# Folding the weights beside the last normalised tiles, the attention bias added by VectorE, and row scores three tiles later

## What was changed

Seven things move.

- The bias is no longer a row that matmuls add to the values. It is made once, broadcast to 128 rows (`bias_rows`, nine matmuls for each half), copied to `beff_bc`, and VectorE adds it to the rows of x (`add_bias`): tiles 0 to 7 beside value tiles 4 to 11, tiles 8 to 15 behind attention tiles 4 to 11.
- The fold starts behind the fourth shell product, before the last norms and the projections; its steps come in halves of four summands. Feature products 2 and 3 go behind value tiles 0 and 3.
- The norms use psA and psB in place of psF, and VectorE and ScalarE take each one step later.
- Row scores stand three value tiles later (tiles 3 to 14 in place of 0 to 11), and the maxima and some key scores follow.
- ScalarE moves each folded pair one place earlier in its order.
- W_out and W_v are requested earlier, between the pieces of x.
- The casts of w13, 7168 columns of 8192, are issued as they were.

```diff
@@ gpsimd_program
-        for t0, t1 in X_PIECES[:-2]:
+        for t0, t1 in X_PIECES[:5]:
             e.wait_ge(landed(f"x{t0}"), 16)
         e.dma_start(out=wo_t..., in_=W["woT"]...)
         for q in range(4):
+            t0, t1 = X_PIECES[5 + q]
+            if q % 2 == 0:
+                e.wait_ge(landed(f"x{t0}"), 16)
             e.dma_start(out=wv_nat[:, q * 2048:(q + 1) * 2048], ...)
-        for t0, t1 in X_PIECES[-2:]:
-            e.wait_ge(landed(f"x{t0}"), 16)
+        e.wait_ge(landed(f"x{X_PIECES[6][0]}"), 16)
+        e.wait_ge(landed(f"x{X_PIECES[8][0]}"), 16)
@@ score order
     def rows_beside(tt):
-        c, r = divmod(tt, 4)
+        c, r = divmod(tt - 3, 4)
...
+    MAX_BESIDE = {7: 0, 8: 1, 12: 2}
     def keys_beside(tt):
-        c, r = divmod(tt, 4)
-        return [(c - 1, c * r + i) for i in range(c)]
+        first = [(0, tt - 7)] if 7 <= tt < 11 else []
+        second = [(1, 2 * (tt - 8) + i) for i in range(2)] if 8 <= tt < 12 else []
+        third = [(2, 3 * (tt - 12) + i) for i in range(3)] if tt >= 12 else []
+        return first + second + third
@@ tensor_program
+        def bias_rows(half):
+            bank = pair("b", 0)[half]
...
+            at = half * 512
+            group(bank[:, :], [(ones1[0:1, :], bout_row[:, at:at + 512])], final=False)
+            group(bank[:, :], [(bv_col[:, m:m + 1].broadcast_to([128, 128]),
+                                wo_t[:, m * 1024 + at: m * 1024 + at + 512]) for m in range(8)],
+                  first=False).then_inc(*pe.tick("beff", half))
@@ order of TensorE, before
-        proj(0)
-        proj(1)
-        fold(0)
-        fold(1)
-        proj(2)
-        fold(2)
-        phi(0)
-        fold(3)
-        proj(3)
-        phi(1)
-        fold(4)
-        fold(5)
-        phi(2)
-        fold(6)
-        fold(7)
-        group2(pc[0:1, :], pd[0:1, :], [bv_col[:, m:m + 1] for m in range(8)], ...)
-        phi(3)
@@ and after
+        for s in range(NTT):
...
+            if s == NTT - 2:
+                bias_rows(0)
+        shell_charge(3)
+        bias_rows(1)
+        fold(0, 0)
+        norms(3)
         proj(0)
+        fold(0, 1)
         proj(1)
+        fold(1, 0)
+        fold(1, 1)
+        fold(2, 0)
+        fold(2, 1)
         proj(2)
+        fold(3, 0)
+        fold(3, 1)
+        proj(3)
+        fold(4, 0)
+        fold(4, 1)
         phi(0)
+        fold(5, 0)
+        fold(5, 1)
+        fold(6, 0)
+        fold(6, 1)
+        phi(1)
+        fold(7, 0)
+        fold(7, 1)
@@ values
-            e.matmul(pc[:, :], ones1[0:1, :], brow0[0:1, 0:512], start=False, stop=True)
-            e.matmul(pd[:, :], ones1[0:1, :], brow0[0:1, 512:1024], start=False, stop=True)
...
         for tt in range(12):
             values(tt)
+            if tt == 0:
+                phi(2)
+            if tt == 3:
+                phi(3)
@@ vector_program
+        def add_bias(tt):
+            xs = xres[:, tt * D:(tt + 1) * D]
+            e.tensor_tensor(xs, xs, beff_bc, ALU.add).then_inc(*dve.tick("xbias", tt))
...
         for tt in range(12):
             row_maxima(tt)
             if tt == 3:
+                features(3)
+            if tt >= 4:
+                add_bias(tt - 4)
+            if tt == 6:
                 maxima(0)
-            if tt == 4:
+            if tt == 7:
                 maxima(1)
-            if tt == 8:
+            if tt == 10:
                 maxima(2)
-        maxima(3)
         for qi in range(NTT):
+            if qi < 3:
+                row_maxima(12 + qi)
+            if qi == 2:
+                maxima(3)
             attended(qi)
+            if 4 <= qi < 12:
+                add_bias(qi + 4)
```

More of the change, by code:

```diff
@@ L224, in program @@
     b2all = xg[1]
-    brow0 = pPT[0:1, 0:1024]
     lnT_3d = [fmA[:, c * 4096:(c + 1) * 4096].rearrange("p (d t) -> p d t", t=512) for c in range(4)]
@@ L298, in wvo @@
         return fmB[:, 12288 + dc * 1024: 13312 + dc * 1024] if dc < 4 else warena[:, 12288 + dc * 1024: 13312 + dc * 1024]
+    beff_bc = hbuf[:, 7168:8192]
     def vpp(kt):
@@ L318, in program @@
     pair_turn = {}
-    for key in ([("w", i) for i in range(8)] + [("b", 0)] + [("v", i) for i in range(12)]
+    for key in ([("b", 0)] + [("w", i) for i in range(8)] + [("v", i) for i in range(12)]
                 + [k for i in range(4) for k in (("v", 12 + i), ("p", i))] + [("p", i) for i in range(4, NTT)]):
@@ L348, in program @@
                 score_turn[("r",) + rows[dc // 2]] = len(score_turn)
-            if dc == 1 and tt >= 4 and tt % 4 == 0:
-                score_turn["m", tt // 4 - 1, 0] = len(score_turn)
+            if dc == 1 and tt in MAX_BESIDE:
+                score_turn["m", MAX_BESIDE[tt], 0] = len(score_turn)
             if dc % 2 == 1 and 0 <= dc // 2 - 4 + len(keys) < len(keys):
@@ L569, in ln_transpose, with shell_charge, norms @@
                        idbf).then_inc(*pe.tick("lntr", ln, tt))
[L572 to L592, removed]
+        def shell_charge(c):
+            e.wait_ge(*act.of("lnev", 1, 4 * c + 3))
+            if c == 0:
+                e.wait_ge(*dve.of("ev_sq"))
+            if c >= 2:
+                e.wait_ge(*dve.of("n2m", c - 2))
+            group((psA, psB)[c % 2][:, :], [(wsq[:, dc * 128:(dc + 1) * 128], lnT(dc, c * 512, (c + 1) * 512))
+                                            for dc in range(NDC)]).then_inc(*pe.tick("shq", c))
+        def norms(c):
+            e.wait_ge(*act.of("sqr", c))
+            group((psA, psB)[c % 2][0:64, :], [(ones_f[0:64, :], kbuf[c % 2][0:64, :])]).then_inc(*pe.tick("n2", c))
+        def bias_rows(half):
+            bank = pair("b", 0)[half]
+            if half == 0:
+                e.wait_ge(landed("woT"), 16)
+                e.wait_ge(landed("bo"), 16)
+                e.wait_ge(*dve.of("ev_small"))
+            at = half * 512
[3 more added lines that the diff above has]
+                  first=False).then_inc(*pe.tick("beff", half))
         def proj(c):
@@ L597, in proj @@
             if c < 2:
-                e.wait_ge(*act.of("evac", 2 + c))
+                e.wait_ge(*dve.of("n2m", 2 + c))
             else:
@@ L610, in phi, with fold @@
                   ).then_inc(*pe.tick("phi", c))
-        def fold(dc):
+        def fold(dc, half):
             pc, pd = pair("w", dc)
[L614 to L625, removed]
+            if half == 0:
+                if dc % 2 == 0:
+                    e.wait_ge(landed(f"wv{dc // 2}"), 16)
+                if dc == 1:
+                    e.wait_ge(*dve.of("beff1"))
+                if dc >= 2:
+                    e.wait_ge(*pair_freed("w", dc))
+            ms = range(half * 4, half * 4 + 4)
+            m = group2(pc[:, :], pd[:, :],
+                       [wv_nat[:, dc // 2 * 2048 + m * 256 + dc % 2 * 128: dc // 2 * 2048 + m * 256 + dc % 2 * 128 + 128]
+                        for m in ms],
+                       [wo_t[:, m * 1024: m * 1024 + 512] for m in ms],
+                       [wo_t[:, m * 1024 + 512:(m + 1) * 1024] for m in ms], first=half == 0, final=half == 1)
+            if half == 1:
+                m.then_inc(*pe.tick("wvo", dc))
@@ L627, in tensor_program @@
+        e.wait_ge(*pool.of("idbf"))
+        for s in range(NTT):
+            if s >= 2:
+                e.wait_ge(*act.of("lnev", 1, s - 2))
+            ln_transpose(1, s)
+            if s % 4 == 1 and 5 <= s:
+                shell_charge((s - 5) // 4)
+            if s % 4 == 3 and 7 <= s:
+                norms((s - 7) // 4)
+            if s == NTT - 2:
[4 more added lines that the diff above has]
+        norms(3)
         proj(0)
+        fold(0, 1)
@@ L628, in tensor_program @@
         proj(1)
-        fold(0)
-        fold(1)
+        fold(1, 0)
+        fold(1, 1)
+        fold(2, 0)
+        fold(2, 1)
         proj(2)
-        fold(2)
+        fold(3, 0)
[3 more added lines that the diff above has]
+        fold(4, 1)
         phi(0)
-        fold(3)
-        proj(3)
+        fold(5, 0)
+        fold(5, 1)
+        fold(6, 0)
+        fold(6, 1)
         phi(1)
-        fold(4)
-        fold(5)
-        phi(2)
-        fold(6)
-        fold(7)
-        pc, pd = pair("b", 0)
@@ L689, in values @@
                 e.wait_ge(*act.of("wvev1", 7))
+            if tt == 3:
                 e.wait_ge(landed("cmask"), 16)
             for dc in range(NDC):
-                e.matmul(pc[:, :], lnT(dc, tt * 128, (tt + 1) * 128), wvo(dc)[:, 0:512], start=dc == 0, stop=False)
-                e.matmul(pd[:, :], lnT(dc, tt * 128, (tt + 1) * 128), wvo(dc)[:, 512:1024], start=dc == 0, stop=False)
+                e.matmul(pc[:, :], lnT(dc, tt * 128, (tt + 1) * 128), wvo(dc)[:, 0:512],
+                         start=dc == 0, stop=dc == NDC - 1)
+                m = e.matmul(pd[:, :], lnT(dc, tt * 128, (tt + 1) * 128), wvo(dc)[:, 512:1024],
+                             start=dc == 0, stop=dc == NDC - 1)
+                if dc == NDC - 1:
+                    m.then_inc(*pe.tick("vp", tt))
```

(52 more changed lines are left out.)

## What the kernel has to compute

```python
h = layernorm(x)
q = tanh(h @ W_charge.T + b_charge)[..., 0]
phi_c = mags * q[..., None] ** arange(5)
shell = h @ W_shell.T + b_shell
shell = shell / max(norm(shell), 1e-12)
proj = shell @ omega.T + rff_bias
phi_s = concat([cos(proj), sin(proj)]) * rff_scale
phi = (phi_c x phi_s, 320 wide) @ W_combine.T          # 64 features
attn = softmax(causal(phi @ phi.T * decay / temp))
x = x + ((attn @ (h @ W_v.T + b_v)) @ W_out.T + b_out)
h = layernorm(x)
x = x + sum over the top 2 of 16 experts: gate * mlp_e(h)
      + shared_mlp(h)
```

## Baseline

| | before |
|---|---|
| median of 3 runs | 865.95 us (860.65 to 886.28) |
| profiled execution, its own time | 859.03 us |
| its span, slowest core | 857.4 us |
| spans of the eight cores | 838.3 to 857.4 us |
| TensorE busy | 734.9 us (86%) |
| VectorE busy | 375.5 us (44%) |
| ScalarE busy | 250.3 us (29%) |
| granted clock, mean of the slowest core | 0.957 |
| chain that ended last: TensorE / DMA / VectorE | 58% / 25% / 8% |

### One profiled run, no edit

The page is one execution under the profiler, slowest core; times in us unless marked ns, Lnnn a source line. Parts: engine busy times, 40 slices in busy tenths (PEclk is TensorE's granted clock), DMA queues, the critical chain, the costliest instruction groups (busy, mean ns, idle before and its releaser), DMA issues.

```text
span 857.4 us, 12104 instructions; the slowest of 8 cores (838.3 to 857.4 us)
## 1 busy us (share of the span) xinstructions
PE 734.9 (86%) x4046; PEld 337.3 (39%) x4046; DVE 375.5 (44%) x635; ACT 250.3 (29%) x414; POOL 268.9 (31%) x304
## 2 busy tenths in 40 slices
PE   1468799999889999899888689679979998969992
PEld 0232333334445544444444245334435544433330
DVE  4765734435755467552122122212213223135877
ACT  2567423344352331111322122213213323220000
POOL 0380000000002300022555356445536665115540
PEclk9978999999999999999999999999989999898997
DMA  8999999999977999989859998993893899777997
GB/s 256 271 151 111 110 117 113 108 111 114 147 121 121 135 148 125 112 136 247 187 171 311 201 268 238 290 195 123 235 208 111 276 230 285 177 195 246 313 316 304
DMA packets 54107, 163.64 MB, mean 191 GB/s; under 512 B 19817, under 2 KB 19945, under 8 KB 49440
## 3 DMA queue, kind: packets, MB, share of 16 engines
q0 software_dynamic: 39136, 115.45, 74.7%
q1 hardware_dynamic: 10368, 33.25, 10.8%
q10 hardware_dynamic: 4544, 14.16, 4.5%
HBM read 328.50 MB, written 66.58 MB: 461 GB/s over the span
## 4 chain that ended last, share of the span: by engine, by line
PE 58%; DMA 25%; DVE 8%; issue 5%; ACT 3%; POOL 1%; SPq 0%; DVEq 0%; ACTq 0%; POOLq 0%
PE psA L542 8%; PE psB L542 7%; PE psH L542 6%; DMA fmA<-w13b,hbuf 6%; DMA fmA<-w,hbuf 6%; DMA fmA<-y_dr,hbuf 5%; PE psC L554 4%; PE psD L555 4%; PE psG L542 4%; DMA warena<-w13b,hbuf 4%; PE psD L542 3%; PE psF L692 2%; DMA biasf<-biases 2%; PE psH L693 2%; PE psE L561 2%
## 5 line engine op out<-in xcount | busy, mean ns | idle before, releaser
L1056 ACT COPY hbuf<-psF 128x512 bf16<-128x512 bf16 x47 | 27.6, 586 | 165.9 <-PE psF L561 165.9
L410 POOL DMA_DIRECT2D warena<-sw x2 | 1.1, 548 | 223.8 <-PE psE L561 223.8
L435 POOL DMA_INDIRECT warena<-w_bf,hbuf x31 | 30.7, 989 | 82.1 <-PE psB L542 32.3
L554 PE MATMUL psC<-fmA,hbuf 128*128 128x512 bf16 x124 | 47.0, 379 | 7.0 <-DMA fmA<-w,hbuf 5.6
L502 POOL DMA_INDIRECT fmA<-y_dr,hbuf x32 | 35.7, 1115 | 49.7 <-DVE xres L1490 24.5
L1043 ACT COPY hbuf<-psE 128x1024 bf16<-128x1024 bf16 x47 | 47.9, 1018 | 6.4 <-PE psE L561 6.3
L1469 DVE COPY scr<-psC 128x512 f32<-128x512 f32 x15 | 10.4, 691 | 89.5 <-PE psD L555 89.5
L1469 DVE COPY pPT<-psC 128x512 f32<-128x512 f32 x16 | 11.1, 692 | 86.7 <-PE psD L555 86.7
L561 PE MATMUL psE<-idbf,stage 128*128 128x128 bf16 x304 | 25.7, 233 | 24.9 <-DVE stage L1129 21.5
L555 PE MATMUL psD<-fmA,hbuf 128*128 128x512 bf16 x124 | 47.0, 379 | 0.0
L1469 DVE COPY hbuf<-psC 128x512 f32<-128x512 f32 x16 | 11.1, 691 | 79.0 <-PE psD L555 79.0
(11 more groups left out here) (386 smaller groups left out, 1730.3 us busy)
## 6 DMA issues: line engine op xcount, KB each, us to landing
w_bf<-w13a POOLq DMA_DIRECT2D x64, 448.0 KB, 78.8
y_dr<-hbuf SPq DMA_DIRECT2D x16, 512.0 KB, 6.9
y_dr<-pPT SPq DMA_DIRECT2D x16, 512.0 KB, 9.1
out<-xres ACTq DMA_DIRECT2D x16, 512.0 KB, 8.2
y_dr<-scr SPq DMA_DIRECT2D x15, 512.0 KB, 9.6
warena<-sw POOLq DMA_DIRECT2D x3, 2048.0 KB, 19.9
xres<-x_in SPq DMA_DIRECT2D x4, 1024.0 KB, 24.2
xres<-x_in ACTq DMA_DIRECT2D x3, 1024.0 KB, 19.6
```

Source lines behind the costliest of these rows:

```text
L435: e.indirect_dma_start(out=W13[lane][:, 0:AHEAD], out_offset=None, in_=w13_bf, in_offset=bass.IndirectOffsetOnAxis(ap=widx[:, b:b + 1], ax ...
L554: e.matmul(pc, l, rc[i], start=opens, stop=closes)
L1056: e.copy(hT[s % 2], psF_b[:, 0:512]).then_inc(*act.tick("hTev", s))
```

## A guess before measuring

TensorE was taken to set the end where the change acts. About 11 us before the value tiles plus 7 us of bias matmuls made 18 us; less 6 us for VectorE, 12 us net: 851 us against some 863, range 843 to 861.

## Timing with the edit

New time over old: 0.9943, so faster.

| | before | after |
|---|---|---|
| median of 20 runs each | 864.72 us (855.97 to 935.7) | 857.82 us (853.84 to 896.51) |
| ratio to the kernel before | | 0.9943 (95% interval 0.9917 to 0.9968) |
| profiled execution, its own time | 859.03 us | 864.27 us |
| TensorE / VectorE busy, core 1 | 734.9 / 375.5 us | 724.5 / 392.3 us |

The changed kernel is faster by 0.57% (0.32 to 0.83), some 5 us of 863. The medians take in all runs, the ratio leaves out those in which the cores of one die ran slow at a lower clock. All rows here are of core 1, as those of before.

What follows compares the result with a forecast made beforehand.

Steps and rivals of the forecast that it cites:

- it should last to the end, for the casts move up with TensorE: From attention tile 11 to the kernel's end: the expert casts move up too, so the net 12 us is kept.
- The gain before the value tiles: From the last shell product to the value tiles: 12.6 us won, about 11 us after the two later feature products.
- two feature products: Feature products moved behind value tiles: they cost 1.3 us there, set against the time won before the value tiles.
- The sum for the stretch itself: Last shell product to value tiles: 147 matmuls and one norm about 33 us, plus 4 us clock and wait: 37, not 49.6.
- The bias rows put ahead of the product: Half of the bias-row matmuls, ahead of the last shell product: claimed to fall into idle time of the layernorm stage.
- 32 one-row matmuls: Value tiles: the one-row bias matmuls on TensorE go away, winning 7 us.
- 6 us given back by VectorE: Short attention tiles: row maxima (some 8 us) and five additions (6 us) on VectorE, partly hidden, charged at 6 us.
- The strongest way to the other side: Attention and layernorm: VectorE's 14 us and waiting score banks charged in full, weight loads delay x; ends at 868 us, slower.

## Looking back

### Why the prediction was wrong

The prediction was 851 us against 863 us, a gain of 12 us, with the chance mostly on "within 2%". Measured was a gain of 0.57%, some 5 us (ratio 0.9943, interval 0.9917 to 0.9968).

**The main cause.** The change brings the end of attention tile 11 forward by 17.7 us (260.8 to 243.1, mean of the cores), but the first gather of expert weights by 2.8 us (377.9 to 375.1). That gather has to wait until all 64 casts of the first-layer weights have landed. But for one short hole in the kernel before, these transfers keep the DMA engines full from 37 us on, and GpSimd's wait for them grew from 6.4 to 15.3 us on core 1. TensorE then stands idle at the first routed blocks: it was busy 10.6 of the 20 us from 400 us, and 18.96 in the same window once a sixteenth of the casts was left out. With the casts of one expert of sixteen left out (its blocks took another expert's rows, all gathers kept), the changed kernel took 841.24 us, ratio 0.9784; the kernel before with the same cut stayed at 1.001. So without the late casts the change is worth some 19 us (13 to 26, an estimate from the two intervals), and with them 5 us. Two more runs of the changed kernel say the same from the other side: with the bias additions left out tile 11 ended at 240.2 us, with the row scores put back at 248.9 us, and the ratios were 0.9955 and 0.9962, whose intervals hold the change's own 0.9943; the first gather of expert weights stayed at 377.5 and 377.0 us.

**The step that failed: "it should last to the end, for the casts move up with TensorE".** The prediction saw a stretch with a DMA share of 0.24 in which the casts had run dry, waiting for attention tile 11, and took all of the lead to be kept. The stretch was short. These are the rows of the kernel before around it (busy us of each engine, granted clock, DMA share, GB/s):

```profile
250.00:255.00 5.00, 4.72 (x43) 2.42 (x41) 1.89 (x5) 2.18 (x6) 0.00 (x0) 1.00 0.42 98
255.00:260.00 5.00, 4.76 (x34) 2.33 (x33) 2.77 (x5) 2.88 (x7) 0.00 (x0) 1.00 0.24 56
260.00:265.00 5.00, 5.00 (x47) 2.73 (x46) 3.49 (x8) 1.31 (x3) 3.39 (x7) 1.00 0.31 52
265.00:270.00 5.00, 5.00 (x47) 2.73 (x46) 2.54 (x6) 1.22 (x2) 1.63 (x3) 1.00 0.97 177
```

The 15 us held 5 x (0.58 + 0.76 + 0.69) = 10 us of idle transfer time (10 us in the mean of the cores too), and no more than that can be won by an earlier tile 11. The casts also began 2.8 us later: their first issue moved from 36.5 to 39.3 us (mean), as the loads of W_out and W_v now stand between the pieces of x. And from their first issue to the first weight gather, less the idle time, they took some 4 us longer (331 and 335 us), for which no run shows a cause. What was left of the 10 us was 2.8 us in the mean of that execution, and 5.5 us on core 1. The row that told of it was in the profile before: GpSimd waited 6.4 us for the last cast at 381 us, so the casts were already the last thing that gather waited for. TensorE did not suffer then, since it was in the shared expert until about 411 us, 31 us behind that gather. In the changed kernel it left the shared expert at 397 us, only 22 us behind the gather at 375.5.

**The gain before the value tiles was 18.2 us, where 12.6 had been forecast** (11 after the two feature products that move behind the value tiles). The sum for the stretch itself was right: 37 us were forecast in place of 49.6 from the last shell product to the value tiles, and it took 36.5 (62.2 to 98.7). What was left out is that the stretch starts 5.1 us earlier (67.3 to 62.2; 4.3 us in the mean of the cores). On core 1, 3.5 us of it are an earlier start of the last shell product (63.8 to 60.3), and 1.7 us go with its clock: its eight matmuls took 1.89 us in place of 3.55, at the upper level, 2.4 GHz (the granted clock of the ten us from 60 us was 1.00 in place of 0.81). The clock's part is real on three cores only, for on the other five the product took 1.89 us before too. The earlier start is the larger part. The bias rows put ahead of the product did not bring it, for they stand in the chain with 2.15 us and were not free, as the forecast had them. The norms taken a step later are a possible source, as VectorE was fuller from 40 to 50 us (8.81 us in place of 8.12), but no run put them back alone, so this stays open.

**From the value tiles to the end of attention tile 11 the sum came out, by misses that cancel.** Forecast were 7 us won by 32 one-row matmuls, 1.3 us for two feature products and 6 us given back by VectorE, together nothing. The stretch took 144.7 us before (116.9 to 261.6) and 144.6 us after (98.7 to 243.3). By VectorE's residual adds on core 1, 7.6 us were won until the first attention tile, where 5.7 had been forecast. Then 5.4 us were given back at the first four attention tiles, which have the row maxima (25.2 us in place of 19.8), and 3.1 at the next four, which have additions: 8.5 us in place of 6. The longer tiles behind won 1.2 back. With the additions left out tile 11 ended 2.9 us earlier (mean).

**The strongest way to the other side** was that VectorE and delayed loads of x would cost so much that the kernel is slower, at 868 us. VectorE's cost was 8.5 us on core 1, between the 6 us charged and the 14 us of this way. Layernorm lost nothing to the loads: VectorE waited 8.7 us for x in place of 8.8. It was the casts, which wait for the last piece of x, that began later, by 2.8 us. The Trainium skill says in "DMA: Bandwidth & Descriptors", under the rules for kernel authors, that spreading transfers over SP, ACT and GpSimd brings no bandwidth, since they interleave on the same 16 engines. By that, GpSimd's weight loads and the loads of x from the other two queues share one rate, and the trace agrees: from 20 to 30 us the DMA share was already 0.99 with 332 GB/s in the kernel before, and with W_out requested at 27.5 in place of 30.8 us it was 1.01 with 327 GB/s. The earlier request brought no more bytes.

What stays open: how much of the 19 us between the two kernels with a sixteenth of the casts left out is the freed lead alone, as it is a little more than the 16.8 us of lead at tile 11 in their traces. The range of 13 to 26 us holds both. In the mean of the cores the last gather of those traces is 13.4 us earlier.

### What to carry to other kernels

When a stage is made shorter, follow its lead to the next point where something else has to be ready too, and read there how long the other one was waited for: a wait of GpSimd that costs nothing today (6.4 us for the casts) says that an earlier TensorE will find that other stream in its way. A background stream with a hole in it can move up by at most its idle share times the hole's length, here 10 us (2.8 to 5.5 were measured), and not by the lead. If such a kernel is to gain the rest, the stream has to be made shorter, not the engine faster: here a stream shorter by a sixteenth took the ratio from 0.9943 to 0.9784.

### What the runs showed that had not been expected

- The same eight matmuls, the last shell product, took 1.89 us on all eight cores of the changed kernel, whose TensorE was busy 8.15 to 9.18 of the ten us from 50 us. In the kernel before, busy 4.88 to 6.29 us there, they took 1.89 us on five cores and 3.4 to 3.5 us on three, mostly at 1.2 GHz. A fuller TensorE goes with the upper clock here, but the emptier one had it on most cores too, so one core's trace does not tell.
- A short wait can cost more than its own length. With the row scores put back, and for their sake a feature product ahead of the value tiles, TensorE waited 3.6 us ahead of the value tiles, and behind that the granted clock stood at 0.66 in the ten us from 100 us (0.66 to 0.74 on the eight cores, 1.00 on all of them in the changed kernel), with matmuls 0.43 us apart in place of 0.22 in the first value tile. The low clock is read behind the wait; no run varied the wait alone.
- One more gather of a set of expert weights per core, 3.1 MB, cost the kernel before some 9 us at the blocks where it came: with it the distance to the whole kernel grew from 3.4 us at gather 24 to 12.2 us at gather 36 (669.7 against 657.5 us).
